# A fused attention and mixture-of-experts layer: expert 0 takes the rows of the last three tiles by products with a 0/1 matrix

## The edit

- Expert 0's gather is issued when tiles 0 to 8 are scattered. Rows of tiles 9 to 11 reach expert 0 by products: each late tile's scaled rows (`late_z`) times a 0/1 matrix of 128 rows by 480 slots (`late_hot`), summed in PSUM over the transposes of the gathered rows. Tiles 9 to 11 are scattered after that gather; then experts 1, 0 (again, for ids and weights) and 2 to 7 are gathered.
- The last batches are (9), (10, 11) instead of (9, 10), (11). Batches are routed one iteration sooner.
- The weights of a row move from VectorE (`assign`) to GpSimd (`weights`); reciprocals become powers. One power call gives both the inverse deviation and the deviation.
- In attention: `v_product` before `scores` on TensorE; `residual` before `shift` on VectorE; the four copies of v become two (columns of wv in another order), the two of x and of the attention output one each, and the row of ones is a column ahead of the transpose.
- The splits of w13 for experts 0 and 1 move into iterations 11 to 15; loads of w13 for experts 2 and 3 ahead of the late gathers. `stay_warm(34)` and `stay_warm(20)` become `stay_warm(4)`.

```diff
-ROUTED = {7: 0, 11: 1, 15: 2}
-SCATTERED = {8: (0,), 9: (1,), 10: (2,), 12: (3,), 13: (4,), 14: (5,), 16: (6,), 17: (7,), 18: (9, 10, 11)}
-HALVED = (7,)
+ROUTED = {6: 0, 10: 1, 14: 2, 16: 3}
+SCATTERED = {7: (0,), 8: (1,), 9: (2,), 11: (3,), 12: (4,), 13: (5,), 15: (6, 7), 16: (8,)}
+LATE = 9
+HALVED = (E - 1,)
...
-BATCHES = [(0, 1, 2), (3, 4, 5), (6, 7, 8), (9, 10), (11,)]
+BATCHES = [(0, 1, 2), (3, 4, 5), (6, 7, 8), (9,), (10, 11)]
...
 # sync engine
-            sp.wait_ge(s_disp, 32 * NT)
-            for e in range(E):
+            def gather(e):
                 sp.dma_start(zs[:, e, :, :],
                              slots[e * CAP:(e + 1) * CAP, :].rearrange("(c p) r -> p c r", p=CR)).then_inc(s_zs[e], 16)
-                if e == 0:
-                    residual(9, NT)
-            for e in range(2, E):
+
+            sp.wait_ge(s_disp, 32 * LATE)
+            gather(0)
+            residual(9, NT)
+            for e in range(2, 4):
                 sp.wait_ge(s_wl, 2 * (e - 1))
                 load_w13(e)
+            sp.wait_ge(s_late, 32 * (NT - LATE))
+            sp.wait_ge(s_zn, 1)
+            gather(1)
+            gather(0)
+            for e in range(2, E):
+                gather(e)
+            for e in range(2, E):
+                if e >= 4:
+                    sp.wait_ge(s_wl, 2 * (e - 1))
+                    load_w13(e)
                 sp.wait_ge(s_down, 2 * (e - 1))
                 load_w2(e)
...
 # tensor engine
-                for x, w, first in ((xT0, wv0_sb, True), (xT1, wv1_sb, False)):
-                    for two in range(2):
-                        mm = pe.matmul(v_o[two * HALF:two * HALF + S, :], x[:, g, lo + two * S:lo + (two + 1) * S],
-                                       w[:, :], start=first, stop=not first)
+                for two in range(2):
+                    for n, w in enumerate((wv0_sb, wv1_sb)):
+                        for odd in range(2):
+                            mm = pe.matmul(v_o[odd * HALF:odd * HALF + S, two * D // 2:(two + 1) * D // 2],
+                                           xT[0:(P, D1 + 1)[n], n, g, lo + two * S:lo + (two + 1) * S],
+                                           w[:, odd * D // 2:(odd + 1) * D // 2], start=(n == 0), stop=(n == 1))
                 mm.then_inc(s_vp, 1)
...
                 if j >= 2:
                     values(j - 2)
-                if j < NPAIR:
-                    scores(j)
                 if 1 <= j <= NPAIR:
...
                     v_product(j - 1)
+                if j < NPAIR:
+                    scores(j)
+                if 1 <= j <= NPAIR:
...
                     turn_probs(j - 1)
...
                     down(e, 1, range(MH)).then_inc(s_down, 1)
+                    if e == 0:
+                        turn(1)
                     down(e, 3, range(MH)).then_inc(s_down, 1)
...
-            stay_warm(34)
-            pe.wait_ge(s_disp, 32 * NT)
-            stay_warm(20)
-            turn(0)
+            def late_product(t):
+                pe.wait_ge(s_latez, t - LATE + 1)
+                pe.wait_ge(s_onehot, t - LATE + 1)
+                for n, bank in enumerate((b4, b5)):
+                    mm = pe.matmul(bank[:, 0:CAP], late_z[t - LATE][:, n * P:(n + 1) * P], late_hot[:, t - LATE, :],
+                                   start=(t == LATE), stop=(t == NT - 1))
+                    if t == NT - 1:
+                        mm.then_inc(s_zt, 1)
+
+            stay_warm(4)
+            pe.wait_ge(s_v, 2 * NPAIR)
+            late_product(9)
+            positions(4, late_pos)
+            pe.wait_ge(s_zn, 1)
+            for n, bank in enumerate((b4, b5)):
+                for c in range(CC):
+                    pe.matmul(bank[:, c * CR:(c + 1) * CR], zn[:, c, n * P:(n + 1) * P], ident_sb[0:CR, 0:CR],
+                              start=False, stop=False)
+            late_product(10)
+            late_product(11)
             for e in range(E):
                 expert(e)
...
 # scalar engine
-                for two in range(2):
-                    for odd in range(2):
-                        row, lo = two * HALF, odd * HALF
-                        act.copy(vbd[lo:lo + S, j % 2, two, :, odd, 0:HD],
-                                 v_o[row:row + S, :].rearrange("p (a b d) -> p a b d", b=2, d=HD)[:, :, odd, :]).then_inc(s_v, 1)
+                for odd in range(2):
+                    lo = odd * HALF
+                    act.copy(vbd[lo:lo + S, j % 2, :, :, odd, 0:HD],
+                             v_o[lo:lo + S, :].rearrange("p (a b d) -> p a b d", a=2, d=HD)).then_inc(s_v, 1)
...
+            act.wait_ge(s_zs[0], 16)
+            for c in range(CC):
+                rms = zs[:, 0, c, RMS_COL:RMS_COL + 1]
+                act.mul(zn[:, c, 0:D], zs[:, 0, c, 0:D], rms)
+                ins = act.mul(zn[:, c, D:2 * P], zs[:, 0, c, D0:D], rms)
+            ins.then_inc(s_zn, 1)
+            weight(3)
+            weight(4)
             prepare(0)
...
 # vector engine
-                dve.tensor_tensor(slot[:, 2 * lo:2 * hi], over[:, 0:2 * n], base[:, 0:2 * n], ALU.add)
-                dve.wait_ge(s_ratio, b + 1)
...
+                dve.tensor_tensor(slot[:, 2 * lo:2 * hi], over[:, 0:2 * n], base[:, 0:2 * n], ALU.add).then_inc(s_slot, 1)
+                if lo >= LATE:
+                    dve.wait_ge(s_places, 16)
+                    dve.wait_ge(s_slot, b + 1)
+                    link(dve.tensor_reduce(first[:, some], slot[:, 2 * lo:2 * hi].rearrange("p (a k) -> p a k", k=2), AX.X, ALU.min))
+                    for t in tiles:
+                        i = t - LATE
+                        dve.tensor_scalar(late_hot[:, i, :], places_sb, first[:, i:i + 1], None, ALU.is_equal).then_inc(s_onehot, 1)
...
                     divide(j - 2)
+                if j - 1 in PROJECTED:
+                    residual(PROJECTED[j - 1])
                 if j < NPAIR:
                     shift(j)
...
+                if 12 <= j < 16:
+                    split_rest(*divmod(j - 12, 2))
+            assign(3, late_pos)
+            residual(11)
+            route(4)
+            gap(3)
+            late_rows(11)
+            norm2(9)
+            assign(4, late_pos)
+            gap(4)
             norm2(10)
-            route(3)
-            residual(11)
             norm2(11)
-            assign(3, pos_o)
-            route(4)
-            assign(4, pos_o)
...
 # gpsimd
+            def weights(b):
+                tiles = BATCHES[b]
+                n, lo, hi = len(tiles), tiles[0], tiles[-1] + 1
+                some = slice(lo % GT, lo % GT + n)
+                pool.wait_ge(s_hots, b + 1)
+                pool.wait_ge(s_ratio, b + 1)
+                pool.tensor_scalar(total[:, some], ratio[:, some], 1.0, None, ALU.add).then_inc(s_share, 1)
...
+                pool.tensor_tensor(wts[:, some, 0], total[:, some], small_sb[:, NEG0:NEG0 + n], ALU.pow).then_inc(s_share, 1)
...
+                if j in ROUTED and j < NPAIR:
+                    weights(ROUTED[j])
+                if j == NPAIR:
+                    late_rows(9)
+            late_rows(10)
             power2(11)
-            for t in SCATTERED[NPAIR + 2]:
-                scatter(t)
+            weights(3)
+            pool.wait_ge(s_zs[0], 16)
+            scatter(9)
+            weights(4)
+            scatter(10)
+            scatter(11)
```

More of the change, by code:

```diff
@@ L88, in shape_constants @@
     experts = np.tile(np.arange(E, dtype=np.float32), (P, 1))
-    power = np.full((P, 3), -0.5, np.float32)
+    small = RMS_EPS / 4
+    line = [-0.5] * GT + [0.5] * GT + [1.0, 1.0 + small, 1.0] + [LN_EPS, small * LN_EPS, LN_EPS] + [-1.0] * GT
+    power = np.tile(np.array(line, np.float32), (P, 1))
     ids = (np.arange(NT)[None, :] * P + np.arange(P)[:, None]).astype(np.float32)
@@ L94, in shape_constants @@
     c["ident"] = np.eye(P, dtype=np.float32)
+    c["places"] = np.tile(np.arange(CAP, dtype=np.float32), (P, 1))
     return c
@@ L739, in copy_attention, with split_high @@
                 act.wait_ge(s_ot, j + 1)
[L740 to L743, removed]
+                act.copy(oT[:, :, g, lo:lo + 2 * S].rearrange("p n (a b) -> p n a b", a=2),
+                         b7[:, 0:2 * P].rearrange("p (n a b) -> p n a b", n=2, a=2)[:, :, :, 0:S]).then_inc(s_oT, 1)
             def weight(b):
-                n = len(BATCHES[b])
+                n, at = len(BATCHES[b]), BATCHES[b][0] % GT
                 act.wait_ge(s_gap, b + 1)
-                act.activation(ratio[:, 0:n], gapd[:, 0:n], ACT.Exp).then_inc(s_ratio, 1)
+                act.activation(ratio[:, at:at + n], gapd[:, at:at + n], ACT.Exp).then_inc(s_ratio, 1)
+            def split_high(e, n):
+                par = e % 2
+                if n == 0:
+                    act.wait_ge(s_raw[par], 48 * (e // 2 + 1))
+                if e >= 2 and n == 0:
+                    act.wait_ge(s_up, FIRST[e - 1])
+                act.copy((wah, wbh)[n][:, par, :], (rawa_sb, rawb_sb)[n][par]).then_inc(s_wh, 1)
```

(59 more changed lines are left out.)

220 lines of the change are left out of this document (111 added, 109 removed).

## What the kernel has to compute

```python
h = concat([patches @ W + b + pos_emb, txt])         # 32 sequences x 48 tokens x 192: 1536 rows
h = h + attention(layernorm(h))                      # 12 heads of 16, rope, causal, biases
x = layernorm(h)                                     # the expert layer's input
logits = x @ gate_w.T                                # 8 experts
top_p, top_i = top_k(softmax(logits), 2);  w = top_p / sum(top_p)
pos = place of each (row, choice) in its expert's list, in row order;  keep = pos < 480
buf[expert, pos] = x                                 # 8 experts x 480 places x 192
z = rmsnorm(2 * buf) * norm_w                        # per expert
g, u = split(z @ w13);  y = buf + (silu(g) * u) @ w2 # hidden size 512
out = h + sum over the two choices of w * y[expert, pos]
```

## The kernel as it stood

| what | before |
|---|---|
| device time, median of 3 runs | 300.86 us (299.78 to 301.94) |
| the profiled execution's own time | 301.36 us |
| its span | 299.5 us |
| PE busy | 257.7 us (86%), 1920 instructions |
| VectorE busy | 175.0 us (58%), 529 instructions |
| ScalarE busy | 127.6 us (43%), 337 instructions |
| GpSimd busy | 120.4 us (40%), 130 instructions |

### Its profile

How to read it: one execution, slowest core, us unless ns; L and a number is a source line. 1 busy time by engine, 2 the same in 40 slices (tenths; PEclk the granted TensorE clock), 3 DMA queues, 4 the chain that set the end, 5 groups by cost and what they waited for, 6 DMA issues and landing times.

```text
span 299.5 us, 5442 instructions
## 1 busy us (share of the span) xinstructions
PE 257.7 (86%) x1920; PEld 208.4 (70%) x1922; DVE 175.0 (58%) x529; ACT 127.6 (43%) x337; POOL 120.4 (40%) x130
## 2 busy tenths in 40 slices
PE   7897899799689998867378799999999999999940
PEld 3675677576577676656223489898989899999930
DVE  6644545877867786465791344838383838383320
ACT  0133646666655667362050351717171717261300
POOL 7333112243254626305553002636363545454560
PEclk9999789999989999797559999999999999999995
DMA  7931799930000021010112994827272727331331
GB/s 235 303 141 40 176 217 211 183 69 3 3 28 31 30 80 58 28 42 30 57 39 78 246 244 100 209 65 179 68 176 94 149 94 151 64 40 12 38 37 13
DMA packets 26538, 30.40 MB, mean 102 GB/s; under 512 B 3181, under 2 KB 22865, under 8 KB 26512
## 3 DMA queue, kind: packets, MB, share of 16 engines
q1 hardware_dynamic: 19232, 24.01, 30.8%
q0 software_dynamic: 5760, 5.39, 10.9%
q10 hardware_dynamic: 1520, 0.67, 0.9%
HBM read 19.71 MB, written 10.11 MB: 100 GB/s over the span
## 4 chain that ended last, share of the span: by engine, by line
PE 67%; issue 8%; DVE 6%; POOL 6%; DMA 6%; ACT 3%; SPq 1%; POOLq 0%; DVEq 0%; ACTq 0%
PE bank L626 13%; PE scores L445 6%; PE scores L612 4%; PE scores L613 4%; PE scores L606 4%; PE scores L605 4%; PE scores L609 4%; PE bank L468 4%; PE bank L423 3%; PE scores L452 3%; POOL slots L1163 3%; DMA early<-in_patches 2%; PE bank L399 2%; PE bank L400 2%; PE bank L592 2%
## 5 line engine op out<-in xcount | busy, mean ns | idle before, releaser
L1202 POOL DMA_INDIRECT out_rows<-blank,tok x32 | 55.6, 1738 | 76.0 <-DVE blank L1093 66.0
L817 ACT ACTIVATE blank<-scores 128x480 f32<-128x480 f32 (+1 forms) x36 | 19.0, 527 | 66.2 <-PE scores L613 66.2
L626 PE MATMUL bank<-w_sb,blank 128*120 128x192 f32 x256 | 43.2, 326 | 0.3 <-DVE blank L1108 0.3
L626 PEld LDWEIGHTS bank<-w_sb,blank 128*120 128x120 f32 x256 | 41.3, 183 | 0.5 <-issue 0.5
L1108 DVE TENSOR_TENSOR blank<-blank,scores 128x480 f32<-128x480 f32 (+1 forms) x36 | 21.6, 599 | 30.3 <-ACT blank L817 30.3
L1163 POOL DMA_INDIRECT slots<-rows,slot x24 | 25.8, 1074 | 20.2 <-DVE rows L994 14.8
L719 ACT COPY vbd<-bank 48x96 f32<-48x96 f32 x64 | 15.2, 238 | 39.2 <-PE bank L423 38.1
L605 PE MATMUL scores<-z0h,wah 128*128 128x480 f32 (+1 forms) x72 | 26.9, 374 | 0.4 <-ACT z0h L785 0.4
L612 PE MATMUL scores<-z,wbh 128*128 128x480 f32 (+1 forms) x72 | 25.6, 356 | 0.3 <-DVE z L1083 0.3
L609 PE MATMUL scores<-z0l,wah 128*128 128x480 f32 (+1 forms) x72 | 25.8, 358 | 0.0
L606 PE MATMUL scores<-z0h,wal 128*128 128x480 f32 (+1 forms) x72 | 25.7, 358 | 0.0
(11 more groups left out here) (148 smaller groups left out, 533.4 us busy)
## 6 DMA issues: line engine op xcount, KB each, us to landing
early<-in_w SPq DMA_DIRECT2D x8, 512.0 KB, 4.8
early<-in_w SPq DMA_DIRECT2D x16, 256.0 KB, 6.5
w_sb<-in_w SPq DMA_DIRECT2D x8, 384.0 KB, 3.6
slots<-blank SPq DMA_DIRECT2D x1, 3045.0 KB, 18.8
keys<-slots SPq DMA_DIRECT2D x8, 380.6 KB, 8.1
early<-in_patches SPq DMA_DIRECT2D x4, 384.0 KB, 7.6
h_all<-in_hinit SPq DMA_DIRECT2D x1, 864.0 KB, 6.9
early<-in_tokw SPq DMA_DIRECT2D x1, 576.0 KB, 5.2
```

The costliest lines, as they stand in the source:

```text
L626: mm = pe.matmul(o, hT[:, m, c * CR:(c + 1) * CR], w2_sb[:, par, m, :], start=(m == 0), stop=(m == MH - 1))
L1202: pool.indirect_dma_start(out=out, out_offset=bass.IndirectOffsetOnAxis(ap=tok[:, e, c:c + 1], axis=0), in_=yw[e % 2][:, c, :], in_offset= ...
```

## Forecast, written ahead of the run

It took the handover to be bound last by tile 11's work on VectorE, and the experts from expert 1 on by PE. Sum: 300.9 - 13 (handover) + 2 (clock) - 4 (attention) = 286 us, range 278 to 294.

## On the chip

Faster: a run takes 4.8% less time than it did.

| what | before | after |
|---|---|---|
| device time, median of 4 runs | 300.94 us (299.78 to 301.94) | 286.22 us (285.27 to 287.79) |
| ratio | | 0.9517, 95% interval 0.9461 to 0.9574 |
| span of the profiled execution | 299.5 us | 284.7 us |
| last values product of attention starts | 140.86 us | 139.81 us |
| first product with z's upper part (`z,wbh`) starts | 170.35 us | 155.08 us |

The kernel is 14.7 us faster. Three numbers of each trace say where: attention ends 1.05 us sooner, the handover is 14.22 us shorter, and the experts take 0.47 us more.

A forecast was written before the change was run, and what follows sets the result against it.

The forecast's parts named there:

- The handover saves 13 us: Between attention and expert 0: expert 0 gets through its first product at about 157.5 us, before 170.35 us; minus 13 us.
- Fewer warming products make expert 0 start at half clock, 2 us: At expert 0's start: 54 warming products shrink to 4, so its first microseconds may run at half clock; plus 2 us.
- Attention gains 4 us: Value product ahead of scores, fewer vbd copies, residual under scores: some 0.3 us in each of 16 iterations, minus 4, uncertain.
- Merged copies are part of the gain: In attention: the four vbd copies become two, counted within the minus 4 us, with no size of its own.
- The lead is kept: In the experts: from expert 1 on PE sets the pace, so the time won earlier stays; expert 1's gather just fits.
- The way to 305 us: GpSimd delays attention's rotation by 1 us an iteration and expert 1's late gather stalls PE: 305 us; slower by over 1%: 0.03.

## Afterwards

### Why the prediction was right: the handover, and two misses that cancelled

The forecast was 286 us (278 to 294); measured were 286.22 us.

The main cause of the gain is the handover from attention to expert 0. Before, the landing of all scatters (2.33 us, the last issued at 159.85 us) and the gather (3.82 us), scaling and transposes stood in series behind the queue of the last tiles' scatters (151.9 to 160.8 us) and the routing of tile 11 (until 154.0 us); after, the late tiles reach expert 0 by products with a 0/1 matrix, and no DMA is in the chain. From the last values product to expert 0's first product with z's upper part it took 29.49 us before and 15.27 us after. With the handover of before put back into the changed kernel it took 300.66 us, all of the gain gone; some 1.4 us of that are the warming products that come back with it and ran mostly at half clock.

Step by step:

- **The handover saves 13 us: right in mechanism and nearly in size.** It saved 14.2 us in the trace, 14.4 us when undone. Two terms inside were off and partly cancelled. From tile 11's row to the compare, VectorE was to take about 4 us, until 152.5 to 153.5 us, and took 1.9 us, until 149.98: the slots of the earlier batch and the one-hot choices of this one were already done when the row was ready (148.08 us). The other 1.0 us is attention's earlier end. The gather was to be in by 148 to 150 us, and its rows were being scaled at 144.5. The four late products were to take 1.6 to 3.3 us and took 3.47 us at the full clock: the price per product was halved, since the trace records each fp32 product as two instructions (32 records for 16 products of 192 columns in 5.20 us, so 0.33 us each; 480 columns take 0.87).
- **Fewer warming products make expert 0 start at half clock, 2 us: wrong.** With 4 in place of 54 the granted clock was 1.00 in expert 0 and 0.99 from 147 to 155 us; it was low (0.59) only from 143 to 147 us, in tile 9's products. Without the last four too, the handover was 1.2 us longer in the trace, expert 0 was still at the full clock, and the time wasn't told apart. The late products and the transposes are themselves enough work.
- **Attention gains 4 us: wrong in size, 1.05 us in the trace.** (0.3 us in each of 16 iterations would be 4.8.) The forecast saw the copies of v leave the chain, which they did, but not what came in. ScalarE's order had changed as well, and the forecast didn't name it. Its copy of x stands ahead of k and q and waits 12.2 us in total for TensorE's turn of x. Moved behind them, the kernel took 282.65 us, clear of 286.22, and attention was 6.4 us shorter in the trace; 2.8 of these come in a stretch that ran at half clock before and now doesn't. Two more causes are read from the trace and not shown by times. TensorE waits 1.58 us for the one-hot choices of the third batch, with a stretch at clock 0.57 behind it; routing an iteration later made attention 2.3 us shorter in the trace, but kernels with the same attention differ by up to 3.2 us there, and the kernel took 289.91 us, so the earlier routing seems to pay. Filler products in three waits kept the clock up, with attention 4.1 us shorter in the trace and a time of 284.68 us, not told apart. These figures overlap and don't add up.
- **Merged copies are part of the gain: not shown.** With the copies apart the kernel took 287.64 us, and the interval of its ratio overlaps that of the changed kernel.
- **The lead is kept: right.** The experts took 129.62 us, before 129.15; expert 1's gather cost TensorE no wait, as forecast. It has no slack: its rows were scaled at 167.25 us and TensorE began on them at 167.31, and with attention shortened by ScalarE's copy order, TensorE waited 1.00 us for them.
- **The way to 305 us (GpSimd delays rotation, expert 1's gather stalls): it didn't happen.** Attention didn't get longer, and TensorE had no wait for expert 1. GpSimd comes close to being a limit in another place: with routing one iteration later, VectorE waited 4.15 us for a power that stood behind six scatters. Even then TensorE's last wait, 1.51 us, was for the gathered rows.

That the total was right within 0.3 us is luck: the handover gave 3 us more than its net term (14.2 against 13 - 2) and attention 3 us less (1 against 4). That it is faster, and by the handover, isn't luck. The orders of the three engines belong together: with VectorE's order alone undone the kernel took 301.28 us, with TensorE's alone 291.05 us, and with all three undone 289.22 us. The new orders by themselves are worth some 3 us by the medians, with intervals that overlap. Why VectorE's alone costs 15 us was read from one iteration's waits (ScalarE held k and q for 2.24 us behind x) and from more stretches at half clock, and not tested by a run of its own.

### What to carry to other kernels

Where a scatter and a gather through HBM stand in series behind the last tiles, fetch the rows of the earlier tiles first and add the last by products with a 0/1 matrix: here it took 6.2 us of DMA latency (2.33 and 3.82) and nearly as much of queued scatters (154.1 to 159.9 us) out of the path, for 3.5 us of late products. An order inside a software pipeline is one change over all engines: check for each in-order queue whether a wait moved to its head now holds work that is ready. Before reading a small difference from one trace, see how far traces of kernels with the same code in that stage differ (here 3.2 us, by where the clock fell). When something shortens the path, look at what had no slack (here expert 1's gather and the scaled rows of expert 0) before expecting the next gain in full.

### What the runs showed of the hardware

In the changed kernel's attention the granted clock falls to 0.50 (1.2 GHz) three times, at about 35, 62 and 127 us, each time after a wait of TensorE: 2.59, 1.25 and 1.58 us. Behind the last, the products of the values took 1.50 us in place of 0.89. But such a wait doesn't decide it alone. With ScalarE's copy of x behind k and q the same three waits stand in the trace, the last two 1.2 and 3.6 us sooner; behind the first the clock falls again, but from 42 to 134 us it stays at 1.00. Filling the three waits with products that compute nothing kept the clock at 1.00 from 16 to 136 us; attention ended 4.1 us sooner in that trace, and it fell to 0.50 afterwards, in the handover. A power on GpSimd took 0.85 to 0.99 us with three columns (once 1.80) and 0.71 to 0.85 us with two, and a product of three columns there took 0.20, 0.20 and 0.93 us in the three batches of one run, so small steps on GpSimd aren't safely small.
